# The preparing block of a two-layer kernel moved into the first layer's own programs

## The edit

The preparing block is gone. Its steps stand in the first turns of the layer's own programs. SyncE loads the first sequence of x ahead of everything else on its queue, then the rows of `hot` that are used, the other constants and the second sequence. ScalarE's queue loads the parameters in a new order, in three parts, the fold's with its 64 used rows only. TensorE multiplies the table ahead of the first transposes, into the score banks Z, and folds the weights right behind the first projection, into Y and BC. VectorE scales the bias rows behind the first normalisation and makes the copies behind the first q. GpSimd masks the bias behind the first k. The wait for the second layer's parameters comes at the end of ScalarE's program.

```diff
 PARAMS0 = [
-    ("fc1", D), ("w1", HID), ("w2", HID), ("fc2", D), ("table", 1),
-    ("lora_b", HID),
-    ("wqk", D), ("wv_gate", D + E0), ("bqk", 1), ("gamma0", 1), ("gamma1", 1), ("beta0", 1), ("beta1", 1),
-    ("bv", S), ("corr", NT * E0), ("up", HID), ("down", HID),
+    ("table", 1), ("wqk", D), ("bqk", 1), ("gamma0", 1), ("gamma1", 1), ("beta0", 1), ("beta1", 1),
+    ("wv_gate", D + E0), ("bv", S), ("corr", NT * E0), ("up", HID),
+    ("fc1", D), ("w1", HID), ("w2", HID), ("fc2", D),
+    ("down", HID), ("lora_b", HID),
 ]
-CONSTS0 = [("hot", BIASW), ("sel", HID), ("ones", P), ("before", NT * E0 * E0)]
+CONSTS0 = [("hot", BIASW), ("ones", P), ("sel", HID), ("before", NT * E0 * E0)]
...
-        with ExitStack() as sctx:
...
-            block = sctx.enter_context(nc.Block())
...
         @block.sync
+            def skewed_bias(sp):
+                sp.wait_ge(rows_ok, 2)
+                sp.dma_start(skew_d[:, :], rows[:, :]).then_inc(skew_out, 16)
+                sp.wait_ge(skew_out, 16)
+                sp.dma_start(bias[:, :], bass.AP(tensor=skew_d, offset=P - 1, ap=[[BIASW - 1, P], [1, S]])
+                             ).then_inc(skew_in, 16)
             def turn(sp, s, on):
+                if s.i == 1:
+                    lo = atc["sel"][0]
+                    sp.dma_start(cst_t[0:BUCKETS, 0:lo], cst0_d[0:BUCKETS, 0:lo]).then_inc(hot_in, 16)
+                    sp.dma_start(cst_t[:, lo:wc], cst0_d[:, lo:wc]).then_inc(cst0_in, 16)
+                if s.i == 2:
+                    skewed_bias(sp)
...
         @block.gpsimd
+                    if a.i == 0:
+                        pool.wait_ge(first_in, 32)
                     nc.gpsimd.tensor_scalar(kT[:, :], uq[:, :], prm("gamma1"), prm("beta1"), ALU.mult, ALU.add
                                             ).then_inc(k_ok, 1)
+                    if a.i == 0:
+                        pool.wait_ge(skew_in, 16)
+                        nc.gpsimd.affine_select(out=bias[:, :], in_=bias[:, :], compare_op=ALU.is_ge, fill=MASKED,
+                                                base=0, pattern=[[1, S]], channel_multiplier=-1).then_inc(bias_ok, 1)
...
         @block.scalar
+            fold, rest = at0["fc1"][0], at0["down"][0]
+            act.dma_start(cst.tile[:, :], cst.dram).then_inc(first_in, 16)
+            act.dma_start(prm_t[:, 0:fold], prm0_d[:, 0:fold]).then_inc(first_in, 16)
+            act.dma_start(prm_t[0:LAT, fold:rest], prm0_d[0:LAT, fold:rest]).then_inc(fold_in, 16)
+            act.dma_start(prm_t[:, rest:w0], prm0_d[:, rest:w0]).then_inc(rest_in, 16)
+            for f in for_layer1:
+                act.dma_start(f.tile[:, :], f.dram).then_inc(layer1_in, 16)
+            act.wait_ge(first_in, 32)
...
             over_sequences(act, turn, 2, 3)
+            act.wait_ge(layer1_in, 16 * len(for_layer1))
...
         @block.tensor
+            def bias_rows(pe):
+                pe.wait_ge(hot_in, 16)
+                pe.wait_ge(tab_ok, 1)
+                pe.matmul(Z[0][:, :], tab[:, :], cst0("hot")[0:BUCKETS, 0:S], start=True, stop=True).then_inc(table_ps, 1)
+                pe.matmul(Z[1][:, 0:BIASW - S], tab[:, :], cst0("hot")[0:BUCKETS, S:BIASW], start=True, stop=True
+                          ).then_inc(table_ps, 1)
+            def folded(pe):
+                pe.wait_ge(fold_in, 16)
+                pe.matmul(Y[:, :], prm("fc1")[0:LAT], prm("w1")[0:LAT], start=True, stop=True).then_inc(fold_ps, 1)
+                for c in range(NC):
+                    mm = pe.matmul(BC[0][:, c * P:(c + 1) * P], prm("w2")[0:LAT, c * P:(c + 1) * P],
+                                   prm("fc2")[0:LAT], start=True, stop=True)
+                mm.then_inc(fold_ps, 1)
...
                     pe.matmul(G[(9 * a.par) % 2][:, :], prm("wqk"), xnT[:, a.par, :], start=True, stop=True
                               ).then_inc(qk_ps, 1)
+                    if a.i == 0:
+                        folded(pe)
                     hidden(a, 1)
...
                     if t == 0 and on[0]:
+                        if s.i == 0:
+                            pe.wait_ge(first_in, 32)
+                            bias_rows(pe)
                         pe.wait_ge(xn_ok, s.i + 1)
...
         @block.vector
+                if u == a.i == 0:
+                    dve.wait_ge(bias_ok, 1)
...
+            def table_columns(dve):
+                dve.wait_ge(first_in, 32)
+                dve.wait_ge(hot_in, 16)
...
+            def scaled_rows(dve):
+                dve.wait_ge(table_ps, 2)
...
+            def weights_made(dve):
+                dve.wait_ge(cst0_in, 16)
+                dve.wait_ge(rest_in, 16)
+                nc.vector.tensor_copy(identb[:, :], identf).then_inc(made, 1)
+                nc.vector.tensor_copy(selb[:, :], cst0("sel")).then_inc(made, 1)
+                nc.vector.tensor_copy(lora_w[:, :], prm("lora_b")).then_inc(made, 1)
+                dve.wait_ge(fold_ps, 2)
+                nc.vector.tensor_copy(w1f[:, :], Y[:, :]).then_inc(made, 1)
+                nc.vector.tensor_copy(w2f[:, :, :].rearrange("p c d -> p (c d)"), BC[0][:, :]).then_inc(made, 1)
...
                     ln_chain.end()
+                    if s.i == 0:
+                        table_columns(dve)
...
                     nc.vector.tensor_scalar(qT[:, :], uq[:, :], prm("gamma0"), prm("beta0"), ALU.mult, ALU.add
                                             ).then_inc(q_ok, 1)
+                    if a.i == 0:
+                        weights_made(dve)
...
                     normalise(s, x, (2, 3))
+                    if s.i == 0:
+                        scaled_rows(dve)
```

More of the change, by code:

```diff
@@ L221, in layer0 @@
         x_in = [sem("x_in0"), sem("x_in1")]
+        first_in, fold_in, rest_in, hot_in, cst0_in, layer1_in = (sem("first_in"), sem("fold_in"), sem("rest_in"), sem("hot_in"),
+                                                                  sem("cst0_in"), sem("layer1_in"))
+        tab_ok, table_ps, rows_ok, skew_out, skew_in, bias_ok = (sem("tab_ok"), sem("table_ps"), sem("rows_ok"), sem("skew_out"),
+                                                                 sem("skew_in"), sem("bias_ok"))
+        fold_ps, made = sem("fold_ps"), sem("made")
         const_ok, rstd_ok, xn_ok = sem("const_ok"), sem("rstd_ok"), sem("xn_ok")
@@ L387, in hidden @@
                         pe.wait_ge(relu_ok, 8 * a.i + g - 2)
+                if a.i == 0 and g == NC + 1:
+                    pe.wait_ge(made, 5)
                 w = prm("up")[:, (g - 1) * P:g * P] if g <= NC else w1f[:, (g - 5) * P:(g - 4) * P]
@@ L413, in output @@
                     pe.wait_ge(hs_ok, NC * (b.i + 1))
+                    if b.i == 0:
+                        pe.wait_ge(rest_in, 16)
                 out, q = Y[:, t * P:(t + 1) * P], slice(t * P, (t + 1) * P)
@@ L468, in turn @@
                         pe.wait_ge(z_ok, 3 * a.i)
+                    else:
+                        pe.wait_ge(rows_ok, 2)
                     scores(a, 0, Z[0], 0)
@@ L590, in normalise @@
                     last.then_inc(xn_ok, 1)
+            def table_columns(dve):
+                dve.wait_ge(first_in, 32)
+                dve.wait_ge(hot_in, 16)
+                nc.vector.tensor_scalar(tab[:, :], cst0("ones")[0:BUCKETS], prm("table")[0:BUCKETS], None, ALU.mult
+                                        ).then_inc(tab_ok, 1)
+            def scaled_rows(dve):
+                dve.wait_ge(table_ps, 2)
+                nc.vector.tensor_scalar(rows[:, 0:S], Z[0][:, :], float(D) ** 0.5 / STD2, -MU / STD2, ALU.mult, ALU.add
+                                        ).then_inc(rows_ok, 1)
+                nc.vector.tensor_scalar(rows[:, S:BIASW], Z[1][:, 0:BIASW - S], float(D) ** 0.5 / STD2, -MU / STD2,
+                                        ALU.mult, ALU.add).then_inc(rows_ok, 1)
+            def weights_made(dve):
[7 more added lines that the diff above has]
+                nc.vector.tensor_copy(w2f[:, :, :].rearrange("p c d -> p (c d)"), BC[0][:, :]).then_inc(made, 1)
             def turn(dve, s, on):
```

## The computation

```python
xn = layernorm(x)                       # x: 16 sequences of 512 tokens, 128 wide
x = x + attn0(xn) + ffn0(xn)            # first layer
xn = layernorm(x)
x = x + attn1(xn) + ffn1(xn)            # second layer

def attn0(x):                           # single head, Laplacian attention
    qk = silu(x @ wqk + bqk); q = qk * gamma[0] + beta[0]; k = qk * gamma[1] + beta[1]
    v = silu(x @ wv + bv)
    sim = q @ k.T / S + table[bucket(i - j)] * sqrt(128)     # relative position bias
    attn = where(causal, 0.5 * (1 + erf((sim - mu) / (std * sqrt(2)))), 0)
    return attn @ v

def ffn0(x):                            # 8 routed experts, 2 chosen, and a shared one
    lat = x @ fc1.T
    routed = sum(score_e * (relu2(lat @ w1[e].T) @ w2[e].T)) @ fc2.T
    return routed + relu2(x @ up.T) @ down.T
```

## Where the time went without the edit

| | |
|---|---|
| timed, median of 3 | 1266.45 us (1266.36 to 1269.77) |
| the profiled execution, its own time | 1276.12 us |
| its span in the profile | 1274.3 us |
| TensorE busy (PE) | 1119.3 us, 88% |
| VectorE busy (DVE) | 769.6 us, 60% |
| ScalarE busy (ACT), GpSimd busy (POOL) | 593.4 us, 502.4 us |
| granted TensorE clock over the span | 0.934 |
| granted clock, slices 12 to 16 of 40, in tenths | 9, 7, 7, 6, 8 |
| TensorE busy, slices 12 to 16, in tenths | 9, 5, 5, 6, 8 |
| first load issued | 0.72 us |
| moved in the first 60 us | 6.53 MB |
| the preparing block's five copies on VectorE (lines 183, 184, 186, 192, 193) | 0.21, 0.41, 0.41, 0.68, 0.68 us |

### One profiled run, no edit

The page is one execution under the profiler, slowest core; times in us unless marked ns, Lnnn a source line. Parts: engine busy times, 40 slices in busy tenths (PEclk is TensorE's granted clock), DMA queues, the critical chain, the costliest instruction groups (busy, mean ns, idle before and its releaser), DMA issues.

```text
span 1274.3 us, 25227 instructions
## 1 busy us (share of the span) xinstructions
PE 1119.3 (88%) x10142; PEld 662.2 (52%) x10158; DVE 769.6 (60%) x1605; ACT 593.4 (47%) x818; POOL 502.4 (39%) x476
## 2 busy tenths in 40 slices
PE   2999999999995568998999999999999999997764
PEld 1576767677674234544545544544544544553322
DVE  2868687786863147665666666666666666655400
ACT  0544343443530103655556555555555555554361
POOL 1344353443533554354354355255255255250000
PEclk9999999999997768998999999999999999997686
DMA  5000000000000332343543443443443443442111
GB/s 188 17 17 10 10 17 9 17 9 9 1 1 5 76 81 56 80 116 79 105 111 94 104 119 96 94 122 93 93 117 98 94 122 95 95 120 57 35 54 60
DMA packets 83181, 88.52 MB, mean 69 GB/s; under 512 B 11495, under 2 KB 65784, under 8 KB 82936
## 3 DMA queue, kind: packets, MB, share of 16 engines
q1 hardware_dynamic: 68520, 61.58, 21.9%
q10 hardware_dynamic: 14544, 25.32, 5.8%
HBM read 43.28 MB, written 34.41 MB: 61 GB/s over the span
## 4 chain that ended last, share of the span: by engine, by line
PE 36%; DVE 11%; DMA 9%; POOL 4%; issue 4%; ACT 2%; SPq 2%; POOLq 0%; DVEq 0%
PE l_AVB L1105 12%; PE l_MB L1045 6%; DVE l_negmax L1228 5%; PE l_TB L1088 3%; DMA l_Q<-l_mT 3%; PE l_MB L1063 3%; PE l_X L1182 2%; PE l_G L1160 2%; DMA l_K<-qk_parts 2%; DMA qk_parts<-l_parts 2%; DVE l_negmax L1233 2%; PE l_TB L1063 2%; DVE l_negmax L1230 2%; PE l_G L1174 1%; PE l_X L1151 1%
## 5 line engine op out<-in xcount | busy, mean ns | idle before, releaser
L977 ACT ACTIVATE l_E<-l_TB 128x1024 f32<-128x1024 f32 x310 | 317.9, 1025 | 325.1 <-PE l_TB L1063 325.1
L1228 DVE TENSOR_REDUCE l_negmax<-l_MB 128x2 f32<-128x1024 f32 x124 | 151.7, 1223 | 80.9 <-PE l_MB L1063 78.9
L1105 PE MATMUL l_AVB<-l_E,l_V 128*16 128x512 f32 (+3 forms) x2048 | 180.7, 502 | 2.8 <-ACT l_E L977 2.8
L1230 DVE TENSOR_REDUCE l_negmax<-l_MB 128x2 f32<-128x768 f32 x124 | 118.7, 957 | 80.1 <-PE l_MB L1063 80.1
L1045 PE MATMUL l_MB<-l_K,l_Q 48*128 48x512 bf16 x992 | 124.5, 309 | 45.2 <-DMA l_K<-qk_parts 17.3
L1233 DVE TENSOR_REDUCE l_negmax<-l_MB 128x4 f32<-128x1024 f32 x62 | 75.9, 1225 | 125.7 <-PE l_MB L1063 125.6
L1088 PE MATMUL l_TB<-l_Q,l_K 51*128 51x512 bf16 x992 | 122.9, 305 | 29.9 <-DMA l_Q<-l_mT 23.4
L915 POOL TENSOR_SCALAR l_mparts<-l_negmax 128x64 bf16<-128x64 f32 x16 | 6.2, 389 | 327.8 <-DVE l_negmax L1233 327.8
L1045 PEld LDWEIGHTS l_MB<-l_K,l_Q 48*128 48x128 bf16 x992 | 33.8, 94 | 176.2 <-DVE l_negmax L1228 80.3
L891 POOL TENSOR_TENSOR l_rope<-l_rope,consts_sb 128x1024 f32<-128x1024 f32 x32 | 75.3, 2352 | 116.1 <-DMA l_rope<-l_rope 116.1
L1105 PEld LDWEIGHTS l_AVB<-l_E,l_V 128*16 128x16 f32 x2048 | 58.8, 106 | 112.1 <-issue 94.3
(11 more groups left out here) (180 smaller groups left out, 2272.5 us busy)
## 6 DMA issues: line engine op xcount, KB each, us to landing
head_rows<-l_avs ACTq DMA_DIRECT2D x64, 256.0 KB, 2.8
qk_parts<-l_parts SPq DMA_DIRECT2D x32, 384.0 KB, 3.9
l_Q<-qk_parts SPq DMA_DIRECT2D x192, 64.0 KB
l_K<-qk_parts SPq DMA_DIRECT2D x192, 64.0 KB
l_rope<-l_rope SPq DMA_DIRECT2D x64, 128.0 KB, 2.0
resid<-x SPq DMA_DIRECT2D x16, 256.0 KB, 2.8
l_heads<-head_rows SPq DMA_DIRECT2D x16, 256.0 KB, 3.6
l_normed<-recip_rows ACTq DMA_DIRECT2D x16, 256.0 KB, 3.7
```

Source lines behind the costliest of these rows:

```text
L977: nc.scalar.activation(E[:, j % 2, 1024 * n:1024 * n + 1024], banks[:, :, :].rearrange("p b c -> p (b c)"), ACT.Exp, scale=SCALE).then_inc ...
L1105: mm = pe.matmul(AVB[32 * h:32 * h + VW, kb * P:S], V[:, t.par, kb, 4 * q + h, :], E[:, buf, c:c + w], start=(kb == 0), stop=(kb == NT - 1))
L1228: last = red(negmax[:, m.par, 3, h:h + 2], banks[:, :, :], AX.X, ALU.max, negate=True)
L1230: red(negmax[:, m.par, 2, h:h + 2], banks[:, :, 0:384], AX.X, ALU.max, negate=True)
```

## Timing with the edit

The edit saved 1.1% of the run time.

The changed kernel takes 1252.31 us (median of 4 runs, 1249.0 to 1254.56) against 1266.41 us before (4 runs, 1266.36 to 1269.77): ratio 0.9889, 95% interval 0.987 to 0.9908, a difference of 14.1 us.

The account below looks back on a forecast made before the run. The prediction took the kernel's start to be bound by latency, not by an engine. Start -18, fold +3.2 and copies +1.5 gave -13.3 us, so 1253 us, range 1248 to 1258.

Parts of the forecast that it names:

- The start is a chain of waits: Kernel start: latency-bound until the first projection at 30.05 us; from there TensorE and VectorE fill time, so shifts pass through.
- x lands near 5 us and the first projection starts near 12, 18 us earlier: Kernel start: x, asked for first, lands at about 5 us; projection starts near 12 us instead of 30, minus 18.
- The table products: Ahead of the first transposes: about 2.5 us long, ending some 1 us later than the normalised x would be ready.
- Loading x first is the change's first half: Kernel start: x is put first, instead of being asked for at 21.05 us, behind the block boundary.
- The fold of the weights costs 3.2 us: Right behind the first projection, where TensorE has no slack: 3.7 us at the slow pace, counted as plus 3.2.
- The five copies of constants and folded weights cost 1.5 us: Ahead of the first scored tile: 2.4 us of VectorE copies, where it waited 0.74 us, counted as plus 1.5.
- Sum: Whole kernel: -18 + 3.2 + 1.5 = -13.3 us, giving 1253 us.
- The bias is off the path: First layer's start: bias ready near 17 us, wanted near 24, so it costs nothing.
- The danger that the second layer's opening runs at a lower clock: Layer 1's opening, about 128 us: a tenth less clock costs about 11 us; with x 3 us later, 1267; slower 0.02.

## Afterwards

### Why the prediction was right, and where its terms were off

The main cause of the 14.1 us is that the first sequence no longer waits until the bias has been made, sent through DRAM and masked, and that its x is there in time. With the bias finished ahead of the first statistics again and all else as changed, the first projection started at 25.80 us instead of 11.03, and the kernel took 1268.8 us, as long as before (ratio 1.001, 0.9995 to 1.0024). So 14.8 of the 19.0 us by which the change brought the first projection forward were the wait for the bias. The other 4.2 us came from the block boundary, the late load of x and the rest of the block together; they were not taken apart further.

- *The start is a chain of waits, and what is cut from it passes to the end.* Right. The second sequence's projection moved by 14.10 us, the end of the first layer by 14.19, the median time by 14.1. In all four experiments the end of the first layer moved as the second sequence's projection did, within 0.1 us.
- *x lands near 5 us and the first projection starts near 12, 18 us earlier.* Right in mechanism, about 1 us short in size: the statistics started at 4.53 us and the projection at 11.03 instead of 30.05, 19.0 us earlier. The table products, which now run ahead of the transposes, did delay them, as said, but by less: from the statistics to the projection there are 6.50 us now and 5.94 before, 0.6 us for the table.
- *Loading x first is the change's first half.* It works only together with the other half, the bias out of the way. With x loaded first in the old preparing block, everything else unchanged, the kernel took 1266.4 us (ratio 0.9996): the statistics then waited for the boundary. With x put behind the constants in the changed kernel it took 1261.68 us, and the end of the first layer lost 8.0 of the 14.2 us. The start comes with the later of two arrivals, x and the prepared state. That is why the two losses, 8.0 us with x late and 15.2 us with the bias ahead again, add up to more than the whole gain.
- *The fold of the weights costs 3.2 us behind the first projection, since part of it may run faster.* The place on the path was right, the size was off. All of it ran at the slow pace: 16.74 - 13.03 = 3.71 us, and the products behind it were slow too until about 20 us, so that VectorE began the first q 9.94 us after the projection's start instead of 5.72, 4.2 us more. With the fold made twice, a second fold of 3.4 us put 3.8 us more between the first and the second sequence's projection.
- *The five copies of constants and folded weights cost 1.5 us on VectorE.* Off the other way. From the end of q to the first scored tile's start there are now 23.75 - 21.51 = 2.24 us instead of 1.36, which makes 0.9 us; on to the second sequence's projection 0.2 us of it was recovered, so 0.7 us were left. The rest of their 2.4 us lies in time in which VectorE had waited for the gates and the scores.
- *Sum.* Forecast -18 + 3.2 + 1.5 = -13.3; measured -19.0 + 4.2 + 0.7 = -14.1 at the second sequence's projection (the start, the fold and what followed it, the copies). The terms missed by 1.0, 1.0 and 0.8 us, and these errors partly cancel: that the total came within 1 us is in part luck.
- *The bias is off the path, ready near 17 us and wanted near 24.* Off the path it is, but with half the slack: the masked bias was ready at 20.1 us and wanted at 23.75. Two things held it, about equally long. The store of its rows took 6.5 us beside the parameter loads instead of 2.2 us, so that the bias landed near 19.4 us; and GpSimd, which masks it behind the first k, was busy with k until 19.50 us.
- *The danger that the second layer's opening runs at a lower clock.* It did not come. In four windows of 20 us from 400 us on, the granted clock was 0.66, 0.84, 0.50 and 0.80 before. In the same work after the change, 14 us earlier, it was 0.66, 0.83, 0.57 and 0.91.

### What to carry to other kernels

A setup block that all engines leave together makes the first item of a pipeline wait for the slowest piece of setup, even for one that is wanted much later (here the bias, wanted only 12.7 us after the start of the first projection); put each step into the engine programs just ahead of its use, and compare the two versions at the second item, where both do the same work again. What moves out of an idle start into a full pipeline is paid in full where its engine has no slack: here a fold of 3.7 us on TensorE cost 4.2 us. Copies of 2.4 us on VectorE, which had been waiting at that place, cost only 0.7 us. The move still paid because 19 us went. An early load and a removed wait are a pair: measure each alone before crediting either.

### What was not expected of the hardware

Here a load's place among others counted for more than its size. The 256 KB of x for one sequence land in 2.8 us as the median over the kernel. Asked for first they were used at 4.53 us, 3.8 us after the issue; asked for at 1.63 us, behind 480 KB of constants on the same queue and beside the parameters on the other, they were there only at 13.44 us, 11.8 us after. Likewise x loaded first in the old block moved the landing of the constants from 7.3 to 9.6 us. The Trainium skill, in "DMA: Bandwidth & Descriptors", section "Issuing engines are not separate DMA queues", says that transfers begun by different engines end up on the same 16 DMA engines and interleave there; the traces agree: with x first and with x behind the constants the 16 engines had a busy share of 0.97 to 1.10 between 4 and 14 us, while both queues had loads under way.

TensorE's slow pace at the start does not show in the granted clock. In the changed kernel these two windows both list a granted clock of 1.00 (the third number from the end), while two instructions of 512 columns took 2.07 us from 13.03 us on and four of 512 columns 1.88 us from 20.10 us on (busy us and count of PE, PEld, DVE, ACT, POOL; granted clock, DMA share, GB/s):

```profile
12.00:14.00 2.00, 2.00 (x3) 0.50 (x2) 0.00 (x0) 0.81 (x1) 0.00 (x0) 1.00 1.04 410
...
20.00:22.00 2.00, 2.00 (x8) 1.04 (x7) 1.70 (x6) 0.84 (x4) 0.14 (x1) 1.00 0.26 78
```

The pace doubled near 20 us, after TensorE had worked almost without a pause from 11.03 us. In the kernel before, it rose near 34 us, behind the first projection at 30.05: two instructions of 512 columns took 1.92 us from 31.92 us on and four 1.88 us from 34.90 us on. With the fold made twice it rose only near 24 us. The fold and the table products of the kernel before, from 8.02 to 14.23 us, all ran at the slow pace, as they do now. Why the pace rises when it does was not tried and stays open.
